# Edge aggregation of a graph layer: a new order of additions and comparisons on VectorE in the fourth part, and of ranks, messages and sums on TensorE

### What is the reference?

```python
# layer 1: x = x + gnn(layernorm(x), W, bias, edge_row=src, edge_col=dst, edge_val=edge_weight)
h = x @ W
msgs = h[edge_col] * edge_val[:, None]
agg = jax.ops.segment_sum(msgs, edge_row, num_segments=N_NODES)
return agg + bias
...
# layer 2: x = x + ffn(layernorm(x)), top-k rows by x @ wr, gelu(sel @ w1 + b1) @ w2 + b2, times the weight
```

### Which lines change?

In the fourth part (`k == PARTS - 1`) a batch on VectorE now begins, behind `make_home`, with `add_up` of the tiles of two batches ago; before, `add_up` stood between the reduction of the ranks and `put_row`. All `make_hot` of a batch now stand behind `put_row`; before, the first stood ahead of the ranks and only the second, if there was one, behind them. In the other parts VectorE's order is as it was. On TensorE, in all parts, `ranks` of the next batch now comes ahead of `message` of this one; the sums stay last.

```diff
@@ group, on VectorE
                 todo = items(k, j, q, bt)
-                for item in todo[:1]:
+                ahead = 0 if k == PARTS - 1 else 1
+                for item in todo[:ahead]:
                     make_hot(k, *item)
+                if not ahead:
+                    for item in items_back(k, j, q, bt, 2):
+                        add_up(k, *item)
...
                 def sums():
-                    for item in items_back(k, j, q, bt, 2):
+                    for item in items_back(k, j, q, bt, 2) if ahead else []:
                         add_up(k, *item)
...
-                for item in todo[1:]:
+                for item in todo[ahead:]:
                     make_hot(k, *item)
@@ body, on TensorE
                 for bt in range(GROUPS_A_STEP):
-                    message(q, bt)
                     if not (k == PARTS - 1 and closes(k, j) and bt == 3):
                         ranks(q if bt < 3 else q + 1, (bt + 1) % 4)
+                    message(q, bt)
                     for item in items_back(k, j, q, bt, 1):
                         aggregate(*item)
```

### What does the profiler show before the change?

The page is one execution under the profiler, slowest core; times in us unless marked ns, Lnnn a source line. Parts: engine busy times, 40 slices in busy tenths (PEclk is TensorE's granted clock), DMA queues, the critical chain, the costliest instruction groups (busy, mean ns, idle before and its releaser), DMA issues. The chain is left out here.

```text
span 2954.7 us, 49074 instructions
## 1 busy us (share of the span) xinstructions
PE 2274.5 (77%) x12451; PEld 1838.3 (62%) x12451; DVE 1919.6 (65%) x4329; ACT 1188.2 (40%) x3509; POOL 1890.8 (64%) x1857
## 2 busy tenths in 40 slices
PE   3767677657988887688888877777777698439997
PEld 2555455446776666467776756666666577329996
DVE  3666666555777676577776655555555499966664
ACT  2666666543444444444444443333233122122221
POOL 1777677777777777777777776555555255542443
PEclk8998989888999999899999988999998899759999
DMA  7899988969999997699998868777777599721222
GB/s 231 251 270 268 270 236 250 242 187 292 308 282 282 280 269 227 197 288 281 285 282 276 264 193 254 232 248 233 231 241 237 176 332 323 272 89 30 43 45 37
DMA packets 306000, 681.89 MB, mean 231 GB/s; under 512 B 45371, under 2 KB 154316, under 8 KB 305562
## 3 DMA queue, kind: packets, MB, share of 16 engines
q1 hardware_dynamic: 171546, 385.89, 45.6%
q0 software_dynamic: 89264, 231.89, 23.4%
q10 hardware_dynamic: 45061, 62.61, 7.5%
HBM read 365.28 MB, written 314.93 MB: 230 GB/s over the span
## 5 line engine op out<-in xcount | busy, mean ns | idle before, releaser
L1092 POOL DMA_INDIRECT space<-msg,put_row x1664 | 1604.9, 964 | 706.9 <-issue 569.7
L964 PE MATMUL agg_ps<-held_rows,hot 128*128 128x256 f32 x2940 | 750.2, 404 | 152.8 <-DVE base L821 152.7
L964 PEld LDWEIGHTS agg_ps<-held_rows,hot 128*128 128x128 f32 x2940 | 564.2, 200 | 246.2 <-issue 138.8
L953 PE MATMUL msg_ps<-window_high,pick 128*128 128x256 f32 x1664 | 520.4, 340 | 214.7 <-ACT msg L1021 115.9
L1021 ACT ACTIVATE msg<-msg_ps,cur 128x256 f32<-128x256 f32 x1664 | 648.5, 476 | 2.9 <-PE msg_ps L954 2.9
L997 ACT ACTIVATE before_sum<-rank_ps,share_bias,share_scale 128x98 bf16<-128x98 f32 x412 | 178.1, 432 | 910.9 <-PE rank_ps L939 900.4
L953 PEld LDWEIGHTS msg_ps<-window_high,pick 128*128 128x128 f32 x1664 | 337.4, 203 | 297.6 <-ACT msg L1021 207.5
L954 PE MATMUL msg_ps<-window_low,pick 128*128 128x256 f32 x1664 | 444.9, 295 | 0.0
L856 DVE TENSOR_TENSOR found<-rank_ps,home 128x392 f32<-128x392 f32 x416 | 234.3, 563 | 213.9 <-ACT before_sum L997 213.0
L954 PEld LDWEIGHTS msg_ps<-window_low,pick 128*128 128x128 f32 x1664 | 339.4, 204 | 6.9
L811 DVE TENSOR_TENSOR hot<-held_rows,known_ps 128x640 f32<-128x640 f32 x294 | 239.9, 816 | 157.7 <-PE agg_ps L964 141.7
(11 more groups left out here) (212 smaller groups left out, 2809.3 us busy)
## 6 DMA issues: line engine op xcount, KB each, us to landing
held_rows<-space SPq DMA_DIRECT2D x294, 642.5 KB
rel<-rel_rows SPq DMA_DIRECT2D x208, 256.0 KB
held_rows<-space SPq DMA_DIRECT2D x65, 514.0 KB, 5.8
window<-h_rows SPq DMA_DIRECT2D x208, 128.0 KB
space<-msg,put_row POOLq DMA_INDIRECT x1664
space<-zero ACTq DMA_DIRECT2D x12, 1542.0 KB
more_rows<-space SPq DMA_DIRECT2D x33, 514.0 KB, 6.1
space<-zero ACTq DMA_DIRECT2D x11, 1349.2 KB, 10.1
```

What stands on the lines that cost most here:

```text
L953: t_.matmul(msg_ps[half][:, i, :], lhsT=pick[:, g, e0:e0 + P], rhs=high[:, g, :], start=True, stop=False)
L964: last = t_.matmul(agg_ps[ring % 2][:, 0, :], lhsT=hot[:, ring % 2, m, :], rhs=data[:, m, 0:D], start=(m == 0), stop=(m == MAIN - 1))
L1092: pool.indirect_dma_start(out=space[k % 2], out_offset=bass.IndirectOffsetOnAxis(ap=put_row[:, bt, kk:kk + 1], axis=0), in_=msg[:, bt, kk, ...
```

### How long did it take before?

| | |
|---|---|
| time, median of 3 | 2960.45 us (2958.47 to 2961.1) |
| profiled execution, its own time | 2956.53 us |
| its span | 2954.7 us |
| mean granted clock of TensorE | 0.917 |
| TensorE matmul busy | 2274.5 us (77%) |
| VectorE busy | 1919.6 us (65%) |
| GpSimd busy | 1890.8 us (64%) |
| ScalarE busy | 1188.2 us (40%) |
| first and last indirect write of the messages | 70.1 us and 2320.3 us |

### What was expected?

A ring between engines was taken to bound the fourth part; opened, batches fall from 6.78 to 5.7 us, saving 86 us over about 80 batches, plus 0 to 10 us from parts one to three: 2873 us, range 2835 to 2918 us.

### Faster or slower?

Change in run time: -4.4%.

The kernel takes 2832.03 us (median of 4, 2825.56 to 2834.6) against 2960.77 us before (median of 4): ratio 0.9562, 95% interval 0.9543 to 0.958, or 129 us less.

What follows compares the result with a forecast made beforehand.

Steps and rivals of the forecast that it cites:

- A ring between engines bounds the fourth part, and no engine is full: Fourth part: a chain between TensorE, ScalarE and VectorE, closed into a ring, sets 6.78 us a batch; no engine is full.
- The addition closes the ring: Fourth part: TensorE's next aggregate waits 2.35 us for VectorE's addition of old sums, which comes after multiplication and reduction.
- The comparisons belong last: Fourth part, VectorE: comparisons go last in a batch, when the sum that frees their buffer is made; no separate size.
- Ranks ahead of the messages hide about 1.1 us of the chain: TensorE: with ranks first, messages of about 1.1 us run while ScalarE and VectorE work on the ranks.
- Parts one to three give 0 to 10 us: Parts one to three: 0 to 10 us saved; in two and three GpSimd sets the pace, so TensorE's order saves nothing.
- The batch comes to 5.7 us: Fourth part: a batch falls from 6.78 us to 5.7 us, put above the three engine floors.
- 86 us: Fourth part: saving forecast for about 80 batches that carry sums, 80 x (6.78 - 5.7).
- 5.4 us of TensorE: Fourth part: TensorE's busy time per batch, taken as a floor of up to 5.4 us.
- The DMA engines' 5.15 us: Fourth part: the DMA engines' busy time per batch, 0.76 x 6.78 = 5.15 us, taken as a floor.
- friction between floors that lie close together: Fourth part: three floors (5.03, 5.15, up to 5.4 us) don't add up without friction, so the batch was put at 5.7 us.
- GpSimd's 5.03 us: GpSimd's floor per batch: four indirect writes at 1.26 us, read in parts two and three, where it sets the pace.
- The way to a slower kernel: Fourth part: aggregate waits for comparisons behind ranks and new `pick`, 0.5 us more in 80 batches, 3000 us; slower: chance 0.03.

### Why was the prediction right in direction and too small in size?

**The main cause of the measured outcome.** The 129 us come from the additions of finished sums on VectorE, which no longer queue behind a comparison and the rank work: with the additions moved first, alone, and all else as before, the kernel took 2828.33 us, ratio 0.9569, against 0.9562 for the whole change. Before, TensorE waited twice for an addition in every step of the fourth part. Once, for 3.49 us, the addition stood behind a comparison that itself waited for TensorE's sum in hand; once, for 2.35 us, it stood behind the rank work alone, with ScalarE's copy of the running sum as its last input. With the additions first both waits go (12 us of TensorE's waits for additions in 400 us were left, of 85 us), and the fourth part goes at the pace of GpSimd's indirect writes: 316 in 400 us, against 242, in each of the four kernels with the additions first.

**A ring between engines bounds the fourth part, and no engine is full: right.** With the order of instructions changed and no work taken away, 118 writes in 200 us became 157.

**The addition closes the ring: right, but told for one wait of two.** The prediction gave the chain from ranks through sum copy and reduction to the addition, which is the 2.35 us wait, and named VectorE's wait at the comparison as a second cost beside it. It didn't say that a comparison stands in the longer wait. With the comparisons moved last and the additions left behind the reduction, the 3.49 us wait fell to 1.27 us with TensorE's old order (2889.02 us, ratio 0.9767) and to 0.45 us with the new one (2841.2 us, ratio 0.9602), while the other stayed at the 2.35 or 1.33 us that it had with the same order of TensorE.

**The comparisons belong last: true only where the additions stay late.** With the additions first, it made no difference that could be told whether the comparisons stood first or last (0.9569 and 0.9566 with TensorE's old order, 0.9568 and 0.9562 with the new one).

**Ranks ahead of the messages hide about 1.1 us of the chain: right for one wait of two.** Alone this took 19 us off (2941.07 us): 1.02 us in each step, at the 2.35 us wait. With comparisons last it is worth 1.7% of the time (0.9602 against 0.9767), with additions first nothing (0.9568 and 0.9569), as GpSimd sets the pace there.

**Parts one to three give 0 to 10 us: right, with 0.** The fourth part began at 1757.6 us before and 1759.1 us after.

**The batch comes to 5.7 us: this term was mis-sized; it measured 5.06 us in the middle of the part, and 438 / 84 = 5.2 us over the whole of it.** This is the step that failed. With 5.06 us the prediction's own sum gives 80 x (6.78 - 5.06) = 138 us; the whole part took (563 - 438) / 84 = 1.49 us less a batch, 125 us, where 86 us had been forecast. Two things made the term too large. First, 5.4 us of TensorE was taken for a floor, but it was read in a stretch full of waits. For the same work (27 and 26 recorded matmuls a batch) TensorE's matmuls are busy 4.78 us a batch after (377.92 us over 79 batches) and 5.17 us before (312.56 us over 60.5): behind a 3.49 us wait a sum ran 4.07 us instead of 2.39 us at a granted clock of 0.58, and over 400 us of the part the granted clock was 0.91 before and 0.97 after. The weight loads, 4.25 us a batch before and 3.98 us after, show the same by less. The DMA engines' 5.15 us was no floor either: their share of 0.95 of 5.06 us is 4.8 us a batch after. Second, 0.3 us and more was added for friction between floors that lie close together. It did not come: GpSimd ran at 5.06 us a batch with the DMA engines at a share of 0.95, and VectorE's waits for writes to land (75 us in 400 us) cost GpSimd nothing.

The Trainium skill, page "Perfetto Trace Analysis", section "Identifying the Most-Contended Engine", says that the matmul busy share is a poor measure of how near TensorE is to its limit, and names the busy share of the weight loads, beside the use of the arithmetic peak, instead. This trace agrees in sense: the weight loads of before would have given a floor of 4.3 us (257.04 us over 60.5 batches) to 4.5 us (131.31 us over 29.5), below GpSimd's 5.03 us, where the matmuls gave 5.2 to 5.4 us.

**The way to a slower kernel (the aggregate waits for comparisons queued behind the ranks) did appear, but small:** TensorE waits for comparisons 17 us in 400 us after, 14 times, where it had waited 85 us for additions. That is 0.2 us a batch where this way to a slower kernel had 0.5 us, and GpSimd's pace covers it.

### What carries over to other kernels?

On an engine that works in order, look for an instruction that waits with an unrelated one queued behind it for which the first one's releaser waits: the trace shows it as two waits of the same two engines for each other, alternating. Then ask for each wait what stood in front of the late instruction last, as two waits that look alike can have different reasons. Here taking the comparison out of the way helped one wait and left the other (ratio 0.9767), while moving the late instruction itself to the front helped both (0.9569). So try first to put work whose inputs are ready (here, additions of finished sums) ahead of anything that can wait. For the new pace, look at a neighbouring stretch that runs free: here GpSimd's 5.03 us a batch there came close to the 5.06 us measured. Busy times read in the stretch with the waits hold their slow clock (here 5.17 us of matmuls a batch against 4.78 us for the same work).

### What did the runs show of the hardware that was not expected?

A short wait of TensorE can cost a good part of itself again in the sum behind it, and not always the same. In the fourth part of the kernel before, 18 of the 19 waits of about 3.5 us that the timeline shows whole were followed by a sum of 3.5 to 4.6 us, where a sum behind no wait took 2.39 us; one was followed by 2.40 us. Of the 19 waits of 2.35 us, 13 were followed by 2.40 us and 6 by 3.94 to 3.99 us. With comparisons last and TensorE's new order, no sum behind the waits of 0.45 and 1.33 us took more than 2.40 us. The granted clock was 0.58 in the stretch of a 4.07 us sum and 0.50, the lower level, in that of a 4.60 us sum of the kernel with TensorE's new order alone.

And in the stretches that it bounded GpSimd kept its 1.26 us for each indirect write (158 in 200 us) whether the DMA engines' share was 0.82 at 243 GB/s (1000 to 1200 us, part two) or 0.98 at 316 GB/s (1800 to 2000 us, part four), both in the kernel after: DMA engines almost full did not slow its pace.
